# One transfer per weight matrix, and the gamma loads on SyncE's queue, in an attention and ternary FFN layer

## The diff under test

The 24 loads of the q, k and v weights become three, each of a whole matrix in eight chunks side by side, and what reads a chunk now depends on the whole matrix. The gamma loads are issued by SyncE's queue instead of GpSimd's. The W1 chunks of the gamma loads become 128 contiguous rows of 1024 of a reshaped view, where they were half-rows of 128 rows of 2048; all elements are still read once.

```diff
-            for c in range(DC):
-                dma("gp", sb[:, c * D:(c + 1) * D],
-                    dr[c * 128:(c + 1) * 128, :], nm, writes=[(nm, c)])
+            dma("gp", sb[:].rearrange("p (c d) -> p c d", c=DC),
+                dr.rearrange("(c p) d -> p c d", p=128), nm, writes=[(nm,)])
...
-                    reads=[(nm, c)], writes=[("sq",)])
+                    reads=[(nm,)], writes=[("sq",)])
...
-        for cc in range(16):
-            for hh in range(2):
-                gamma_chunks.append((d_w1T, cc, hh, 0))
+        d_w1Tf = d_w1T.rearrange("p (c d) -> (p c) d", c=2)
+        for i in range(32):
+            gamma_chunks.append((d_w1Tf, i, None, 0))
...
-                if hh is None:
-                    src = dr[rc * 128:(rc + 1) * 128, :]
-                else:
-                    src = dr[rc * 128:(rc + 1) * 128, hh * 1024:(hh + 1) * 1024]
+                src = dr[rc * 128:(rc + 1) * 128, :]
                 dst = s_gbuf[b][:]
-                S.add("gp", lambda e, dst=dst, src=src: e.dma_start(dst, src),
+                S.add("sp", lambda e, dst=dst, src=src: e.dma_start(dst, src),
                       writes=[("gbuf", b)], dma="gb%d" % b)
...
-                    reads=ln1T_keys + [("wq", c)], writes=[(ppk,)])
+                    reads=ln1T_keys + [("wq",)], writes=[(ppk,)])
```

More of the change, by code:

```diff
@@ L434, in qkv_k @@
                     start=(c == 0), stop=(c == DC - 1)),
-                    reads=ln1T_keys + [("wk", c)], writes=[(ppk,)])
+                    reads=ln1T_keys + [("wk",)], writes=[(ppk,)])
             S.add("dv", lambda e, j=j, g=g, gpair=gpair, pp=pp: e.tensor_scalar(
@@ L452, in qkv_v @@
                     start=(c == 0), stop=(c == DC - 1)),
-                    reads=ln1T_keys + [("wv", c)], writes=[(ppk,)])
+                    reads=ln1T_keys + [("wv",)], writes=[(ppk,)])
             v3 = s_V[:, t * 768:(t + 1) * 768].rearrange(
```

## The computation

```python
q = (x @ Wq.T + bq); k = (x @ Wk.T + bk); v = (x @ Wv.T + bv)   # 16 heads of 64
attn = softmax(where(causal, q k^T / 8, -inf)); out = (attn @ v) @ Wo.T + bo
x = x + layernorm(attn_ref(layernorm(x)))
# FFN with ternary weights
gamma = mean(|W|)                      # for W1 (4096 x 1024) and W2 (1024 x 4096)
Wq = clip(round(W / (gamma + 1e-5)), -1, 1)
out = relu(x @ Wq1.T + b1) @ Wq2.T + b2
x = x + layernorm(ffn_ref(layernorm(x)))
```

## The kernel as it stood

| what | us |
|---|---|
| time, median of 3 runs (lowest, highest) | 3334.34 (3329.82, 3486.61) |
| the profiled execution's own time | 3338.09 |
| its span on the slowest core (all cores 3319.6 to 3336.6) | 3336.6 |
| TensorE busy (79% of the span) | 2628.2 |
| ScalarE busy (56%) | 1867.3 |
| VectorE busy (30%) | 992.4 |
| the 16 DMA engines, mean rate over the span | 49 GB/s |
| one square of a weight chunk, L256 | 1.056 |
| one matmul that sums it, L260 (two per chunk) | 0.609 |
| VectorE's waits for x loads from 190 to 1100 us | 0.6 |

### Its profile

One profiled execution on the slowest core, in us unless ns is written; L12 is line 12 of the kernel. 1 busy time (PEld: TensorE's weight loads), 2 busy tenths in 40 slices (PEclk: granted clock), 3 DMA queues, 4 the chain that ended last, 5 costly groups with the idle time before them and its releaser, 6 DMA issues.

```text
span 3336.6 us, 42228 instructions; the slowest of 8 cores (3319.6 to 3336.6 us)
## 1 busy us (share of the span) xinstructions
PE 2628.2 (79%) x14120; PEld 1170.2 (35%) x14120; DVE 992.4 (30%) x1704; ACT 1867.3 (56%) x2679; POOL 124.0 (4%) x210
## 2 busy tenths in 40 slices
PE   1157777878788878888889883049999999999998
PEld 0023322322222233323323220026556655566554
DVE  0455543241402155422312002841222122221221
ACT  2024566768598836777787995434434444344432
POOL 1100000000000000000000000000000000000000
PEclk9978877989799988999989996569999999999999
DMA  4322222020201011100000004721111111111100
GB/s 74 104 75 75 81 81 81 6 79 4 79 4 29 5 45 45 32 22 16 29 18 4 4 4 127 253 95 33 33 48 48 33 33 46 41 42 32 33 32 20
DMA packets 47826, 162.25 MB, mean 49 GB/s; under 512 B 6528, under 2 KB 6656, under 8 KB 45568
## 3 DMA queue, kind: packets, MB, share of 16 engines
q0 software_dynamic: 23856, 83.91, 9.3%
q1 hardware_dynamic: 23760, 75.63, 6.9%
HBM read 142.75 MB, written 25.17 MB: 50 GB/s over the span
## 4 chain that ended last, share of the span: by engine, by line
PE 57%; ACT 17%; issue 9%; DMA 8%; DVE 7%; ACTq 1%; DVEq 0%; POOL 0%; POOLq 0%; SPq 0%
ACT s_PT L515 9%; PE pSA L833 7%; PE pSB L833 7%; PE pSC L859 7%; PE pSD L859 7%; PE pSA L480 5%; PE pSB L480 3%; PE pBA L504 3%; PE pBB L504 3%; ACT s_PT L522 2%; DMA s_gbuf<-w1Tp 2%; DMA s_gbuf<-w2T 2%; PE pBA L784 2%; PE pSD L448 2%; PE pSD L430 2%
## 5 line engine op out<-in xcount | busy, mean ns | idle before, releaser
L515 ACT ACTIVATE s_PT<-pBA,s_cneg 128x1024 bf16<-128x1024 f32 x512 | 580.5, 1134 | 265.8 <-PE pBA L504 265.5
L515 ACT ACTIVATE s_PT<-pBB,s_cneg 128x1024 bf16<-128x1024 f32 x448 | 508.4, 1135 | 14.3 <-PE pBB L504 14.0
L504 PE MATMUL pBA<-s_QT,s_KT 64*128 64x512 bf16 x1152 | 244.5, 415 | 250.6 <-ACT s_PT L515 234.4
L480 PE MATMUL pSA<-s_PT,s_V 128*128 128x512 bf16 x960 | 405.4, 422 | 17.6 <-DVE s_PT L532 16.4
L480 PE MATMUL pSB<-s_PT,s_V 128*128 128x512 bf16 x960 | 400.9, 418 | 0.1
L532 DVE TENSOR_TENSOR s_PT<-s_PT,s_tri 128x256 bf16<-128x256 bf16 x256 | 74.0, 292 | 669.2 <-ACT s_PT L515 561.0
L833 PE MATMUL pSA<-s_ln3T,s_w1qT 128*128 128x256 bf16 x2048 | 266.3, 273 | 4.6 <-ACT s_ln3T L821 4.6
L833 PE MATMUL pSB<-s_ln3T,s_w1qT 128*128 128x256 bf16 x2048 | 265.8, 272 | 0.0
L504 PE MATMUL pBB<-s_QT,s_KT 64*128 64x512 bf16 x1152 | 243.9, 415 | 22.5 <-ACT s_PT L522 5.0
L504 PEld LDWEIGHTS pBA<-s_QT,s_KT 64*128 64x128 bf16 x1152 | 65.9, 94 | 498.7 <-issue 493.6
L859 PE MATMUL pSC<-s_w2qT,s_hT 128*128 128x512 bf16 x1024 | 229.3, 383 | 6.4 <-ACT s_hT L839 6.4
(11 more groups left out here) (145 smaller groups left out, 3058.4 us busy)
## 6 DMA issues: line engine op xcount, KB each, us to landing
s_xb<-x SPq DMA_DIRECT2D x64, 512.0 KB, 3.8
s_gbuf<-w1Tp POOLq DMA_DIRECT2D x32, 512.0 KB, 5.5
s_gbuf<-w2T POOLq DMA_DIRECT2D x32, 512.0 KB, 5.1
s_wst<-w2T SPq DMA_DIRECT2D x32, 512.0 KB, 5.3
s_wst<-w1Tp POOLq DMA_DIRECT2D x16, 1024.0 KB, 6.8
s_xb<-x POOLq DMA_DIRECT2D x32, 512.0 KB, 3.8
y<-s_outst SPq DMA_DIRECT2D x32, 512.0 KB, 3.0
OTS<-s_OTst POOLq DMA_DIRECT2D x64, 128.0 KB, 2.4
```

The source lines that it names most:

```text
L480: par=par, c=c: e.matmul(pOT[:, 0:512], vsl, s_PT[bb][:, par * 512:(par + 1) * 512], start=(c == 0), stop=(c == nchunks - 1)),
L504: qb=qb: e.matmul(pST[:, par * 512:(par + 1) * 512], s_KT[par * 64: par * 64 + 64, pr * T + c * 128: pr * T + (c + 1) * 128], s_QT[qb][par ...
L515: S.add("ac", lambda e, pST=pST, bb=bb, pg=pg: e.activation(s_PT[bb][:], pST[:], AF.Exp, bias=s_cneg[:, 48 + pg:49 + pg], scale=0.125), re ...
```

## Measured

The edit saved 2.0% of the run time.

The kernel now takes 3267.66 us (median of 10 runs, 3265.16 to 3426.89) where it took 3334.23 us (10 runs beside them): a ratio of 0.9804, 95% interval 0.9792 to 0.9815, so 2.0% or some 65 us less. The highest times of both kernels come from executions in which the cores of one die, or of both, ran at a lower clock, and ratios leave them out. The interval spans the 2% line, so the data do not say on which side of it the change lies.

What follows compares the result with a forecast made beforehand. The prediction took the chain ending last where the change acts first to be the weight loads, each waiting for the one before. 3334 - 42 (weights) - 12 (gamma loads) = 3280 us, range 3258 to 3312 us.

Steps and rivals of the forecast that it cites:

- The shorter prelude: Ahead of attention: three weight loads issued back to back instead of 24 waiting in turn shorten the path by about 42 us.
- The gamma term: First half's groups: gamma loads no longer stand behind spills; 12 us of VectorE's 37.1 us wait leaves the path.
- 105.3 less 61: Prelude: the bias load landed at 105.3 us before; the squaring chain was forecast to end near 61 us.
- Three in about 55 us, the last near 58: Prelude: three one-transfer weight loads, first latency paid once, take about 55 us; the last lands near 58 us.
- The squaring chain ends near 61 us: Prelude: sixteen squaring steps of some 2.4 us after the first matrix end near 61 us.
- the bias load lands then: Prelude: the bias load, queued behind the weights, lands when the squaring chain ends, near 61 us, instead of at 105.3 us.
- I expect a third of that to leave the path; the landing that remains is the reload's own: First half's groups: of VectorE's 37.1 us wait for gamma loads, 12 us goes; the reload's own landing remains.
- The contiguous form brings nothing: Gamma loads: the contiguous W1 chunks move the same rows of 4 KB, so no gain.
- The way to a slower kernel: SyncE's in-order queue: x loads behind gamma reloads expose 3.8 us in each of 28 tiles, 106 us, giving 3398 us; slower 0.04.

## Looking back

### Why the prediction was right, and where it was not

The forecast was 3280 us, range 3258 to 3312, as 3334 - 42 (weights) - 12 (gamma loads). The time is 3267.66 us: within the range, 12 us below the centre. The shorter prelude (the part ahead of attention, with the loads and sums of the weights), forecast as the main cause, is it. The gamma term was mis-sized by more than a factor of two: by core means the prelude brought 2 us less than forecast, the gamma loads 17 us more, and the stages that were to stay as they were took 3.5 us longer.

**The main cause is that the weight loads no longer wait for one another.** Before, 24 loads of 256 KB shared three semaphore names and took 97.6 us one after the other. With the three large transfers alone, and all else as before, the kernel took 3291.84 us, 0.9867 of the time before (interval 0.9849 to 0.9885), and the span in the mean over the cores fell by 43.5 us, where the whole change brings 65.3. It is the waits and not the size of a transfer: 24 small loads without waits between them took 3267.06 us beside 3267.66 us with three large ones. One small load in the chain took about 3.9 us to land and 4.1 us with its issue; without waits the 24 took 49 us together, 2.0 us each (first issue at 3.2 us, the bias row behind the last of them landed at 52.3 us). The Trainium skill, page "DMA: Bandwidth & Descriptors", section "Anatomy of one DMA — SWDGE (gpsimd) path", puts about 2.0 us of each transfer down to setup and completion, whatever its size. The trace is near it: 4.1 us for each load in the chain less 2.0 us for each without waits is 2.1 us.

**Prelude, forecast -42 us, measured -39.9.** With the three transfers alone it was -42.1 us, so the size was right for the weight loads by themselves (105.3 less 61, its own figures, would have been 44). The way to it was not right in every step. "Three in about 55 us, the last near 58" came out shorter: the last matrix landed at 50.0 us, and at 52.3 with the whole change (means over the cores). "The squaring chain ends near 61 us" was near: 62.8 us with the three transfers alone, 65.7 with the whole change, where the first matrix landed at 27.5 us instead of 24.5. And "the bias load lands then" is not what ended the wait: in the kernel after it landed at 53.2 us on core 3, and ScalarE, which works in program order, read it at 65.6 us, after the squares. That the forecast put both at about the same moment is luck: the landing was 8 us earlier than it said, and the end of the squares carried the term. With the squares made early (24 loads without waits) the prelude ended 13.5 us sooner, which shows that they bound it.

**Gamma loads, forecast -12 us, measured about -29 (26.6 in the first half of attention and 2.4 in the first four tiles).** The step that failed was "I expect a third of that to leave the path; the landing that remains is the reload's own". The direction and the mechanism were right (the gamma loads, chunks of W1 and W2 whose absolute values VectorE sums, no longer stand behind the spills of the attention output in one queue), but the share was not. The forecast meant the queue alone, and that alone brought 21.4 us (20.8 and 0.6); the rest came with the contiguous form of the W1 loads. Core means of VectorE's wait for gamma loads, summed from the first score matmul to the last gamma sum, beside the length of that stretch:

| kernel | wait for gamma | first half of attention |
|---|---|---|
| before | 32.7 | 673.5 |
| weight loads alone | 30.2 | 671.3 |
| x and gamma on GpSimd's queue, spills on SyncE's | 22.1 | 662.9 |
| gamma loads placed ahead of the spills | 18.4 | 659.3 |
| gamma loads on SyncE's queue, alone | 13.2 | 652.7 |
| the kernel after, old form of W1 | 13.1 | 652.8 |
| the kernel after, weights in 24 loads without waits | 10.9 | 651.1 |
| the kernel after | 8.8 | 646.9 |

The two columns fall together, by 23.9 and 26.6 us from the first row to the last, and in every row between them the two differ by less than 2 us. So these waits were on the path about one for one, and three quarters of them went, not a third. Of the 20.8 us that the queue move alone took from this stretch, the place behind the spills is worth 14.2 us: with the queues as before and only that place changed, the kernel took 3321.44 us beside 3335.57. The remaining 6.6 us came only with the other queue. On GpSimd's queue a reload is issued 0.56 us after the end of the sum that frees it (sum to 269.03, issue at 269.59 us) and takes 0.53 us to issue; on SyncE's 0.08 us (218.56 to 218.64) and 0.33 us. That fits, and was not isolated. The Trainium skill, page "DMA: Bandwidth & Descriptors", section "Rules for kernel authors", says that spreading transfers over the issuing engines brings no bandwidth and saves only issue time. The trace agrees as to bandwidth: with the queue alone changed a W2 load of the first half landed after 4.5 us instead of 4.9 in the mean over the cores, and half of that is the shorter issue. What the move gained was mostly neither bandwidth nor issue time, but the wait of a load behind another transfer's wait in a queue that works in order.

**"The contiguous form brings nothing" did not hold.** The W1 loads read 128 rows of 4 KB that follow one another, where they read halves of 8 KB rows. With the old form put back the kernel took 3275.0 us, ratio 0.9821 against 0.9804, with intervals that just overlap; the mean over the cores was 3263.5 to 3268.6 us in its four runs against 3257.6 to 3262.6 in nine of the kernel after. VectorE waited 7.0 us for W1 loads in the first half of attention against 3.9. Some 5 us is what the form brought; why such a load lands sooner (4.7 against 5.2 us) is open.

**Not forecast: the moved loads cost a little too.** Nothing holds the first two back at the start, so they move beside the weights: the first matrix landed at 27.5 us instead of 24.5, and the prelude ended at 79.5 us instead of 77.3.

**The way to a slower kernel did not come.** It was that loads of x, held up behind gamma reloads that wait for VectorE, would be waited for in each tile and cost 106 us. The x loads on SyncE's queue do stand behind gamma reloads, and land after 5.2 us instead of 3.8. But VectorE waited 0.8 us for them in the whole first half of attention on the slowest core: two buffers were enough, as forecast.

### What to carry to other kernels

A chain of equal loads in the trace, each starting where the last one landed, costs its latency once per load. Look first at what makes them wait, here a shared semaphore name; separate names and one large transfer gave the same total time.

When a transfer is late although its buffer has long been free, look at what stands ahead of it in its issuing queue: a store that waits for its producer holds back every load behind it. Put loads ahead of such stores, or on a queue of their own.

Small waits of an engine that is 30% busy can all lie on the path, if other engines' work stands behind them in its program order. Compare the length of the stage with the sum of such waits before discounting them.

### What the runs showed of the hardware

The first of three 2,048 KB loads, issued back to back, landed 24.3 us after its issue in the mean over the cores (25.4 on core 3), and each further one came some 12 us later. Without gamma loads beside them the first took 21.3 us. A small load issued behind them on the same queue, 4 KB, landed after 47.4 us, where it took 3.5 us alone; it did not overtake. Behind 24 small loads without waits between them it landed at 52.3 us, right after the last of them.

The exchange of queues, with x on GpSimd's and the spills on SyncE's, made the second half of attention 9.3 us longer, though every transfer there had the size that it had before. Waits for x account for 5.9 us of it (10.3 us instead of 4.4 in the mean over the cores); the rest stays open.

A prelude shorter by 13.5 us brought 6.7 us of the mean span, and nothing of the slowest core's time (3267.06 against 3267.66 us): work that starts earlier is not always finished earlier by as much.
